# Masks as a clamped difference, three of eight made on GpSimd, and three of eight first counts moved from ScalarE to VectorE

### What is the reference?

```python
scores = jnp.einsum('bhnd,bhmd->bhnm', q, k) / jnp.sqrt(jnp.float32(hd))
k_value = max(1, int(N * SPARSITY))              # 512 of 1024
topk_vals = jax.lax.top_k(scores, k_value)[0]
threshold = topk_vals[..., -1:]
scores = jnp.where(scores < threshold, jnp.float32(-1000000000.0), scores)
attn = jax.nn.softmax(scores, axis=-1)
out = jnp.einsum('bhnm,bhmd->bhnd', attn, v)
```

### Which lines change?

M becomes min(Z - threshold, 0) in bfloat16, and the identity that transposes it holds 2^100 in place of 1. VectorE makes the first five tiles of M, GpSimd the other three, between its preparation of the next first guess and its wait for the flag `exact`. ScalarE does the first counts of five tiles; VectorE does those of the other three, one after each of three rankings, as a number of elements above the guess, which GpSimd then turns into the difference that Sign would give. The scratch output of the Sign counts gets a third buffer.

```diff
--- before.py
+++ after.py
@@ -35,7 +35,7 @@
 ULP = 1.5 * 2.0 ** -24
 SMALL = 2.0 ** -60
 TURN_BITS = 0xBFFFFFFF - (1 << 32)
-FAR = 1e20
+STEEP = 2.0 ** 100
 MARGIN = 2.0 ** -10
 ROUNDS = 2
 UPD1_AFTER = 5
@@ -597,8 +597,10 @@
         shift = two(sb, "shift", [P, T])
         hstep = two(sb, "hstep", [P, T])
         tneg = two(sb, "tneg", [P, T])
-        sign_out = two(sb, "sign_out", [P, N], BF16)
+        sign_out = [sb(f"sign_out{i}", [P, N], BF16) for i in range(3)]
         acc = [sb(f"acc{r}", [P, T]) for r in range(3)]
+        above, guess = sb("above", [P, T]), sb("guess", [P, T])
+        marks = sb("marks", [P, N], BF16)
 
         move, square, far = sb("move", [P, T]), sb("square", [P, T]), sb("far", [P, T])
         safe, flip, den = sb("safe", [P, T]), sb("flip", [P, T]), sb("den", [P, T])
@@ -649,6 +651,7 @@
         s_done = sem("s_done")
         evac_done = sem("evac_done")
         counted = sem("counted")
+        counted_dve = sem("counted_dve")
         p0_ready = sem("p0_ready")
         p1_ready = sem("p1_ready")
         p2_ready = sem("p2_ready")
@@ -664,6 +667,7 @@
         near_ready = sem("near_ready")
         thr_ready = sem("thr_ready")
         m_ready = sem("m_ready")
+        m_pool_ready = sem("m_pool_ready")
         aug_ready = sem("aug_ready")
         augT_done = sem("augT_done")
         d_done = sem("d_done")
@@ -676,7 +680,12 @@
         AUGS = 4
         BLK = NB * T
         PAIRS = T
-        CNT = 3 * T
+
+        FA = 5
+        CNT = 2 * T + FA
+
+        MD = 5
+        MP = T - MD
         UNROLL = 6
         FIRST = 6
 
@@ -709,13 +718,13 @@
 
 
         def after_second(k):
-            return CNT * k + 2 * T
+            return CNT * k + FA + T
 
         def after_first(k):
-            return T if isinstance(k, int) and k < 0 else CNT * k + 3 * T
+            return FA if isinstance(k, int) and k < 0 else CNT * k + 2 * FA + T
 
         def after_third(k):
-            return CNT * k + (3 if isinstance(k, int) and k == GROUPS - 1 else 4) * T
+            return CNT * k + (FA if isinstance(k, int) and k == GROUPS - 1 else 2 * FA) + 2 * T
 
         @block.sync
         def _(sp):
@@ -771,7 +780,7 @@
 
         @block.gpsimd
         def _(pool):
-            nc.gpsimd.memset(identb[:, :], 1.0)
+            nc.gpsimd.memset(identb[:, :], STEEP)
             pool.drain()
             nc.gpsimd.affine_select(out=identb[:, :], in_=identb[:, :], compare_op=ALU.is_equal, fill=0.0, base=0,
                                     pattern=[[-1, P]], channel_multiplier=1)
@@ -823,8 +832,18 @@
                     pool.wait_ge(a_loaded[old], turn(k, par, 1, 16 * (LOADS + 1)) + 16 * (LOADS + 1))
                     pool.sem_inc(passed_pool, 1)
                     nc.gpsimd.tensor_scalar(tneg[old][:, :], shift_in[old][:, :], -1.0, None, ALU.mult)
+                    nc.gpsimd.tensor_scalar(guess[:, :], shift_in[old][:, :], 1.0, None, ALU.mult)
                     nc.gpsimd.tensor_scalar(hstep[old][:, :], shift_in[old][:, :], 0.5 * SPACING, None, ALU.mult)
                     pool.drain().then_inc(p0_ready, 1)
+
+                if do_d:
+
+                    if steady or k > 2:
+                        pool.wait_ge(d_done, BLK * (k - 2))
+                    pool.sem_inc(passed_pool, 1)
+                    for t in range(MD, T):
+                        nc.gpsimd.tensor_scalar(M[:, t, :], Z[(z + 1) % 3][:, t, :], thr[par][:, t:t + 1], 0.0, ALU.subtract,
+                                                ALU.min).then_inc(m_pool_ready, 1)
 
                 if do_c:
                     pool.wait_ge(exact, k)
@@ -906,7 +925,11 @@
                 if do_a:
 
                     pool.wait_ge(counted, after_first(k))
+                    pool.wait_ge(counted_dve, (T - FA) * (k + 2))
                     pool.sem_inc(passed_pool, 1)
+
+                    nc.gpsimd.tensor_scalar(acc[0][:, FA:T], above[:, FA:T], 2.0, -float(N), ALU.mult, ALU.add)
+                    pool.drain()
                     nc.gpsimd.tensor_tensor(move[:, :], acc[0][:, :], hstep[old][:, :], ALU.mult)
                     nc.gpsimd.tensor_tensor(square[:, :], acc[0][:, :], acc[0][:, :], ALU.mult)
                     nc.gpsimd.tensor_scalar(safe[:, :], acc[0][:, :], 0.0, None, ALU.is_equal)
@@ -922,7 +945,7 @@
                 if do_c:
                     pool.wait_ge(near_ready, k)
                     if steady or k >= 3:
-                        pool.wait_ge(m_ready, T * (k - 2))
+                        pool.wait_ge(m_ready, MD * (k - 2))
                     pool.sem_inc(passed_pool, 1)
                     nc.gpsimd.tensor_tensor(near_z[:, :], near[:, :], unscale[:, :], ALU.mult)
                     pool.drain()
@@ -939,28 +962,28 @@
                 g = k - 2
                 zb, zn = Z[z], Z[(z + 1) % 3]
 
-                def sign(r, t, source, at, made_before):
+                def sign(r, t, n, source, at, made_before):
 
                     if not isinstance(made_before, int) or made_before >= 2:
                         act.wait_ge(counted, made_before - 1)
-                    nc.scalar.activation(sign_out[t % 2][:, :], source[:, t, :], ACT.Sign, bias=at[:, t:t + 1],
+                    nc.scalar.activation(sign_out[n % 3][:, :], source[:, t, :], ACT.Sign, bias=at[:, t:t + 1],
                                          scale=BELOW, accum_out=acc[r][:, t:t + 1]).then_inc(counted, 1)
 
                 def first(t):
                     if t == 0:
                         act.wait_ge(p0_ready, k + 2)
                     act.wait_ge(evac_done, T * (k + 1) + t + 1)
-                    sign(0, t, zn, tneg[old], after_first(k) - T + t)
+                    sign(0, t, T + t, zn, tneg[old], after_first(k) - FA + t)
 
                 def second(t):
                     if t == 0:
                         act.wait_ge(p1_ready, k + 1)
-                    sign(1, t, zb, tneg[par], after_second(k) - T + t)
+                    sign(1, t, t, zb, tneg[par], after_second(k) - T + t)
 
                 def third(t):
                     if t == 0:
                         act.wait_ge(p2_ready, k + 1)
-                    sign(2, t, zb, tneg[par], after_third(k) - T + t)
+                    sign(2, t, T + FA + t, zb, tneg[par], after_third(k) - T + t)
 
                 def exponent(j):
                     act.wait_ge(d_done, BLK * g + j + 1)
@@ -981,7 +1004,7 @@
                     if do_d and t >= 4:
                         exponent(t - 4)
                 for t in range(T):
-                    if do_a:
+                    if do_a and t < FA:
                         first(t)
                     if do_d and t >= 1 and t < 7:
                         exponent(t + 3)
@@ -1104,8 +1127,8 @@
 
                     if t == 0 and (steady or k > 2):
                         dve.wait_ge(d_done, BLK * (k - 2))
-                    nc.vector.tensor_scalar(M[:, t, :], zn[:, t, :], thr[par][:, t:t + 1], -FAR, ALU.is_lt,
-                                            ALU.mult).then_inc(m_ready, 1)
+                    nc.vector.tensor_scalar(M[:, t, :], zn[:, t, :], thr[par][:, t:t + 1], 0.0, ALU.subtract,
+                                            ALU.min).then_inc(m_ready, 1)
 
                 def evacuate(t):
                     dve.wait_ge(s_done, T * (k + 1) + t + 1)
@@ -1114,6 +1137,8 @@
 
                         if steady or k >= 0:
                             dve.wait_ge(aug_ready, k + 1)
+                    if t == MD and (steady or k >= 2):
+                        dve.wait_ge(m_pool_ready, MP * (k - 1))
                     nc.vector.tensor_scalar(zn[:, t, :], ps_s[t % 2][:, :], shift_in[old][:, t:t + 1], None,
                                             ALU.add, ALU.max, accum_out=top[:, t:t + 1]).then_inc(evac_done, 1)
 
@@ -1142,7 +1167,7 @@
                     dve.wait_ge(miss_ready, k)
                     reduce_flag().then_inc(flag_ready, 1)
                 if do_d:
-                    for t in range(4, T):
+                    for t in range(4, MD):
                         drop(t)
                 if do_a:
                     for t in range(2):
@@ -1182,6 +1207,18 @@
                 if do_a:
                     for t in range(2, 6):
                         evacuate(t)
+                def first(t):
+                    if t == FA:
+                        dve.wait_ge(p0_ready, k + 2)
+
+                        if steady or k >= 0:
+                            dve.wait_ge(p1_ready, k + 1)
+                    dve.wait_ge(evac_done, T * (k + 1) + t + 1)
+
+                    wait(dve, counted_dve, (T - FA) * (k + 1) + t - FA)
+                    nc.vector.tensor_scalar(marks[:, :], zn[:, t, :], guess[:, t:t + 1], None, ALU.is_gt,
+                                            ALU.add, accum_out=above[:, t:t + 1]).then_inc(counted_dve, 1)
+
 
                 if do_c:
                     turn_y(0)
@@ -1191,11 +1228,13 @@
                     if do_c:
```

(13 more changed lines are left out.)

### What does the profiler show before the change?

How to read it: one execution, slowest core, us unless ns; L and a number is a source line. 1 busy time by engine, 2 the same in 40 slices (tenths; PEclk the granted TensorE clock), 3 DMA queues, 4 the chain that set the end, 5 groups by cost and what they waited for, 6 DMA issues and landing times. The chain is left out here.

```text
span 6610.7 us, 105948 instructions
## 1 busy us (share of the span) xinstructions
PE 4822.6 (73%) x24252; PEld 2277.9 (34%) x24652; DVE 4955.3 (75%) x8051; ACT 5035.4 (76%) x8882; POOL 3470.3 (52%) x6900
## 2 busy tenths in 40 slices
PE   7766377677776776777777777677777677666887
PEld 4443123233332332332333333233333233224666
DVE  6654588787887887877778887778887878765776
ACT  3333689799998998998989999889999899862333
POOL 2222456566665665665666666566656566542322
PEclk9887788888888888888888888888888888887898
DMA  3443111111111111111111111111111111113332
GB/s 127 135 129 120 53 40 53 38 52 50 47 47 46 47 47 46 47 50 43 47 51 53 48 47 47 46 47 50 54 48 47 46 47 47 46 32 110 110 114 76
DMA packets 425704, 401.65 MB, mean 61 GB/s; under 512 B 217329, under 2 KB 284913, under 8 KB 424689
## 3 DMA queue, kind: packets, MB, share of 16 engines
q1 hardware_dynamic: 424688, 391.55, 20.6%
HBM read 288.36 MB, written 102.24 MB: 59 GB/s over the span
## 5 line engine op out<-in xcount | busy, mean ns | idle before, releaser
L946 ACT ACTIVATE sign_out<-Z,tneg 128x1024 bf16<-128x1024 f32 x3072 | 3510.7, 1145 | 256.6 <-DVE Z L1117 197.1
L1117 DVE TENSOR_SCALAR_CACHE_REDUCE Z<-ps_s,shift_in 128x1024 f32<-128x1024 f32 x1024 | 1298.3, 1280 | 662.3 <-PE ps_s L1235 577.0
L806 POOL TENSOR_SCALAR Y<-Z,y_scale,y_bias 128x1024 f32<-128x1024 f32 x1024 | 1387.3, 1363 | 224.1 <-issue 173.2
L969 ACT ACTIVATE PR<-ps_d 128x512 f32<-128x512 f32 x2048 | 1214.2, 593 | 373.6 <-PE ps_m L1268 204.3
L1268 PE MATMUL ps_m<-PR,v_in 128*64 128x512 f32 x4096 | 1165.4, 649 | 349.5 <-ACT PR L969 349.5
L1252 PE MATMUL ps_d<-qa,ka 128*128 128x512 bf16 x1793 | 744.3, 415 | 714.1 <-DVE M L1107 612.7
L1128 DVE MAX8 cand<-Y 128x8 f32<-128x1024 f32 x1024 | 1234.7, 1215 | 0.0
L1233 PE MATMUL ps_s<-ka,qa 128*128 128x512 bf16 x1919 | 850.0, 443 | 279.6 <-DVE Z L1117 164.6
L1254 PE MATMUL ps_d<-qb,kb 128*128 128x512 bf16 x2048 | 872.5, 426 | 89.2 <-ACT PR L969 59.0
L1123 DVE TENSOR_SCALAR Y<-Y 128x1024 int32<-128x1024 int32 x1024 | 778.0, 760 | 187.0 <-POOL Y L806 187.0
L1257 PEld LDWEIGHTS ps_d<-identb,M 128*128 128x128 bf16 x8192 | 706.9, 107 | 602.4 <-issue 208.5
(11 more groups left out here) (173 smaller groups left out, 5488.3 us busy)
## 6 DMA issues: line engine op xcount, KB each, us to landing
qa<-q_parts SPq DMA_DIRECT2D x512, 128.0 KB
ka<-k_parts SPq DMA_DIRECT2D x256, 128.0 KB
ka<-k_parts SPq DMA_DIRECT2D x512, 64.0 KB
qb<-q_parts SPq DMA_DIRECT2D x256, 128.0 KB
kb<-k_parts SPq DMA_DIRECT2D x512, 64.0 KB
q_parts<-p_qp SPq DMA_DIRECT2D x96, 256.0 KB
k_parts<-p_kp SPq DMA_DIRECT2D x96, 256.0 KB
att<-oT SPq DMA_DIRECT2D x256, 66.0 KB
```

What stands on the lines that cost most here:

```text
L806: nc.gpsimd.tensor_scalar(Y[t % YRING][:, :], zo[:, t, :], y_scale[:, t:t + 1], y_bias[:, t:t + 1], ALU.mult, ALU.add).then_inc(y_ready, 1)
L946: nc.scalar.activation(sign_out[t % 2][:, :], source[:, t, :], ACT.Sign, bias=at[:, t:t + 1], scale=BELOW, accum_out=acc[r][:, t:t + 1]).t ...
L969: nc.scalar.activation(PR[j % PRING][:, :], ps_d[j % DB][:, :], ACT.Exp, scale=SCALE).then_inc(exp_done, 1)
L1117: nc.vector.tensor_scalar(zn[:, t, :], ps_s[t % 2][:, :], shift_in[old][:, t:t + 1], None, ALU.add, ALU.max, accum_out=top[:, t:t + 1]).th ...
```

### How fast was the old version?

| what | value |
|---|---|
| time, median of three | 6603.83 us (6593.18 to 6608.06) |
| profiled execution, its own time | 6612.45 us |
| span of its profile | 6610.7 us |
| ScalarE (ACT) busy | 5035.4 us, 76% |
| VectorE (DVE) busy | 4955.3 us, 75% |
| TensorE (PE) busy | 4822.6 us, 73% |
| GpSimd (POOL) busy | 3470.3 us, 52% |
| granted clock of TensorE, share of full speed | 0.859 |

### What was predicted before the run?

The prediction took the chain through the threshold, not busiest ScalarE, to bound each round. Terms 1.0 + 3.6 - 1.3 = 3.3 us, less some 0.5, gave 2.8 us times 128, 358 us: 6960 us, range 6780 to 7080.

### Faster or slower?

Slower: a run takes 22.4% more time than it did.

| | before | after |
|---|---|---|
| time, median | 6599.62 us (6593.18 to 6608.06, 4 runs) | 8076.12 us (8070.17 to 8078.62, 4 runs) |
| ratio | | 1.2235, 95% interval 1.2214 to 1.2256 |
| span of the profile | 6610.7 us | 8071.8 us |
| ScalarE busy | 5035.4 us | 4657.7 us |
| VectorE busy | 4955.3 us | 5198.6 us |

The account below looks back on a forecast made before the run.

Parts of the forecast that it names:

- a loss of 358 us: Whole kernel: 2.8 us more in each of 128 middle-stage rounds, giving 6960 us; slower was given 0.87.
- a delay of 1 us: Middle stage: GpSimd's masks end near 3121.4, about 1 us later than VectorE's, moving the third eviction back by 1 us.
- the price of a GpSimd mask: GpSimd's three masks: 1.2 us or more each, judged by a distance pass of the same size averaging 1.354 us.
- The masks' place: Middle stage: GpSimd begins its three masks only after its last small operation, at about 3117.8; VectorE starts at 3114.05.
- The counts on VectorE: Between last eviction and threshold: three counts at 1.279 us less overlap, adding 3.6 us a round.
- 1.3 us of waiting for distances that they fill: VectorE's wait for GpSimd's distances, 94.7 us in 74 rounds: the moved counts fill it, saving 1.3 us a round.
- 0.5 us that ScalarE's earlier end gives back: End of ScalarE's work in each round: its earlier finish returns some 0.5 us a round.
- ScalarE's relief: Middle stage: three counts of 1.145 us leave ScalarE, 3.4 us a round, nearly all becoming its idle time.
- the round that I had assumed: Middle stage, about 39 us a round: VectorE masks, TensorE scores, VectorE evictions, ranking and next threshold close it.

### Why the prediction had the direction and missed the size by a factor of four

**The main cause.** I had forecast a loss of 358 us; it was 1476 us. GpSimd takes 3.70 us for one tile of min(Z - threshold, 0), where I had put about 1.2 us by its passes that make distances of the same shape (1.354 us on average before). In one round of the changed kernel's trace its three masks ran from 4011.89 to 4022.95 us. The second masked block on TensorE waits for the last of them, and the score that the third eviction needs is issued behind that block. So the third eviction came 20.4 us after the start of the masks in place of 10.1 us, where I had forecast a delay of 1 us. With the three tiles made by a product and a sum, 1.20 us each, the kernel took 7194 us in place of 8076 us. This difference of 882 us is the largest part of the loss. In that run the three tiles masked nothing; this does not explain the gain, since the kernel with subtract and mult masked nothing there either and took 8087 us.

**The step that failed: the price of a GpSimd mask.** I took it from another pass on the same engine because shape, input and engine were the same. The operations were not: mult and add there, subtract and min here. Measured per tile: subtract and min 3.70 us, the same into float32 3.70, with a column of zeros for the constant 3.78, subtract and mult 3.71, add and min 3.70; mult and add 1.20 with two columns and 1.12 with one column and a constant. The output's type, the kind of the second operand, the minimum alone and the subtraction alone are thereby ruled out as the one cause. The values are no cause either: the distances, which are not zeros, took 1.24 us. What stays open is the rule behind it: whether the pair has to be exactly mult and add, or whether one of the two operations in its place would already do. No run had mult with min, and none had a single operation over a full tile.

The Trainium skill, GPSIMD Engine Reference, Engine selection, calls GpSimd's elementwise work with one input roughly line-rate. The distances at 1.24 us in the trace of the changed kernel agree with that for mult and add, next to the 1.21 us that VectorE takes to rank a tile of that size; the masks at 3.70 us, also one tile in, do not, and the measurement decides.

**The long masks are not a collision with VectorE.** In the 10.9 us from 4012.00 to 4022.90 us, while GpSimd made its masks, VectorE was busy for 1.83 us, and the shortest and the longest of 173 masks differ by 13 ns. The Trainium skill, SBUF — State Buffer, Who interferes with whom, says that VectorE in its two-port modes and GpSimd block each other for a whole instruction; the constant 3.70 us shows that this is not what made the masks long here.

**The masks' place was seen rightly, their delay even at 1.2 us was too small.** I had reckoned that GpSimd would begin its masks 3.7 us after VectorE began its own and end 1 us later than VectorE did, 128 us in all. With masks of 1.20 us on GpSimd the kernel took 7194 us, with all masks on VectorE 6892 us: 302 us, or 2.4 us a round. In the former GpSimd began its masks 4.75 us after VectorE and ended them 2.0 us later than VectorE ended all eight in the latter; the third eviction then came 2.25 us later (12.85 against 10.60 us after the start of VectorE's masks), which is 288 of the 302 us. The late beginning lies ahead of the masks: the last small operation took 0.70 us on average where it had taken 0.23 us before, one of 0.23 us was added, and 0.37 us passed between the last one and the masks. Why the last one grew is not shown.

**The counts on VectorE came out near the forecast, with one term missing.** I had 3.6 us a round for three counts, less 1.3 us of waiting for distances that they fill, less 0.5 us that ScalarE's earlier end gives back, 230 us in all. With all masks on VectorE and only the counts moved the kernel took 6892 us, 292 us more than before, 2.3 us a round. The count took 1256 ns, and the wait for the distances was gone. The operation of VectorE that turns the distances, beside the counts, rose from 763 to 851 ns, 0.7 us a round (0.088 us times eight), which I had not reckoned with. With it the terms give 2.5 us a round, 320 us. The trace shows what lengthens it: from 2500 to 5500 us of that run, the 182 turning operations that began while GpSimd was making a distance took 1.22 us on average, 147 of them over 1 us, and the other 379 took 0.69 us, none over 1 us. Before, only 48 of 186 that began so took over 1 us. So here the two engines do get in each other's way.

**ScalarE's relief brought no gain that shows.** It was the busiest engine before (5035 us) and lost 384 counts of 1.14 us. In the run with only the counts moved it waited 263.6 us in 3000 us for masked blocks of TensorE, where before it had waited 87.5 us in an equal stretch. I had forecast that nearly all of the relief would become idle time, with 0.5 us a round given back; no run took the counts from ScalarE without giving them to VectorE, so these 0.5 us were not measured. The waits fit the round that I had assumed: it closes through threshold, masks, scores, evictions, ranking and threshold, and ScalarE's counts lie beside it.

**The clock is mostly an effect here.** While TensorE idled for GpSimd its granted clock was 0.50, the lower of its two levels, and it stayed 0.50 from 4022.90 to 4027.50 us, in which the next blocks ran at 0.63 us a product against 0.38 us afterwards. From the first product behind the masks to the third eviction 4.5 us passed, before 3.7 us: 0.8 us of the 10.3 us by which the eviction came later. The mean of 0.777 in place of 0.859 is thus mostly the long idle stretch itself.

**The sum.** The new form of the mask alone: 6596 us, no measurable difference (ratio 1.0005, 0.9992 to 1.0018). The three counts: 292 us. Three masks on GpSimd at 1.20 us: 302 us. The same at 3.70 us: 882 us more. Together 1476 us, the measured loss. The parts depend on the order in which they are added: the counts cost 393 us where the slow masks are in.

### What carries over to other kernels?

Price a pass on GpSimd by the same pair of operations, not by the same shape; where no row has it, leave room in the range for a factor of three, or, where the arithmetic allows it, bring the pass into the form of a product and a sum. Before work is moved off the busiest engine, follow the chain that closes the round: here the three counts left an engine beside that chain and entered it, and the three masks stood directly ahead of a product for which everything waited. With the masks left on VectorE and the counts on ScalarE the new form costs nothing that can be measured.

### What did the runs show of the hardware?

- GpSimd's pass with two operations over 128 x 1024 float32 took 1.12 us (mult, add, one constant), 1.20 us (mult, add, two columns) and 3.70 to 3.78 us (subtract with min, subtract with mult, add with min), with a spread below 1% each. VectorE needed 0.75 us for subtract and min and the same for a comparison and a product.
- bfloat16 or float32 output made no difference on GpSimd: 3.70 us both.
- VectorE's int32 pass over 128 x 1024 took 0.69 us on average when GpSimd was not making a distance as it began, and 1.22 us when it was (379 and 182 passes, in the run with all masks on VectorE and three counts moved).
- TensorE's granted clock was 0.54 on average in 5 us with 1.46 us of products, 0.50 through the 10.9 us without a product that followed and for the 4.6 us of products behind them, and 0.94 on average in the 30.8 us after that.
